# Projecting Q feature-major and gathering each head's rows by DMA

**Profiler page.** How to read it: one execution, slowest core, us unless ns; L and a number is a source line. 1 busy time by engine, 2 the same in 40 slices (tenths; PEclk the granted TensorE clock), 3 DMA queues, 4 the chain that set the end, 5 groups by cost and what they waited for, 6 DMA issues and landing times. The chain is left out here.

```text
span 1842.7 us, 31262 instructions
## 1 busy us (share of the span) xinstructions
PE 1709.6 (93%) x10912; PEld 1410.5 (77%) x10912; DVE 798.1 (43%) x2385; ACT 815.2 (44%) x2172; POOL 636.3 (35%) x857
## 2 busy tenths in 40 slices
PE   0889699999999999999999987999999999999998
PEld 0888578778777778777787765888888888888887
DVE  8996256655566655566655552111111111112111
ACT  5562265655566555556555553232323233232321
POOL 2564154443454444444444437820202020101110
PEclk9899899999999999999999997999999999999999
DMA  1342101111001110011110004310101010101010
GB/s 54 110 139 87 45 1 36 36 35 33 11 28 35 36 35 15 21 35 36 36 35 13 24 35 154 114 69 0 68 0 68 0 68 0 68 0 68 5 40 23
DMA packets 64313, 79.23 MB, mean 43 GB/s; under 512 B 4672, under 2 KB 38208, under 8 KB 64192
## 3 DMA queue, kind: packets, MB, share of 16 engines
q1 hardware_dynamic: 62032, 71.46, 11.6%
q10 hardware_dynamic: 2160, 6.23, 1.1%
HBM read 44.11 MB, written 33.55 MB: 42 GB/s over the span
## 5 line engine op out<-in xcount | busy, mean ns | idle before, releaser
L1123 DVE TENSOR_TENSOR g_lo<-g_raw,g_hi 128x512 fp32r<-128x512 f32 x128 | 98.2, 767 | 547.8 <-ACT g_hi L1115 547.8
L1112 ACT ACTIVATE g_raw<-up_bank,b 128x512 f32<-128x512 f32 x128 | 88.1, 688 | 499.8 <-PE up_bank L1143 499.8
L672 POOL TENSOR_SCALAR probs<-probs,recips 128x128 f32<-128x128 f32 (+1 forms) x512 | 209.4, 424 | 200.2 <-DVE recips L868 200.2
L752 ACT ACTIVATE probs<-probs,neg_max 128x128 f32<-128x128 f32 (+1 forms) x512 | 226.6, 446 | 12.3 <-DVE neg_max L863 11.2
L1141 PE MATMUL up_bank<-x_hi,up_hi 128*128 128x512 f32 x512 | 203.4, 397 | 12.0 <-POOL up_lo L1092 12.0
L1142 PE MATMUL up_bank<-x_lo,up_hi 128*128 128x512 f32 x512 | 203.1, 397 | 0.0
L1154 PE MATMUL out_bank<-down_lo,g_hi 128*128 128x512 f32 x512 | 202.4, 395 | 0.0
L1155 PE MATMUL out_bank<-down_hi,g_lo 128*128 128x512 f32 x512 | 202.3, 395 | 0.0
L1143 PE MATMUL up_bank<-x_hi,up_lo 128*128 128x512 f32 x512 | 202.0, 394 | 0.0
L1153 PE MATMUL out_bank<-down_hi,g_hi 128*128 128x512 f32 x512 | 201.9, 394 | 0.0
L442 PE MATMUL ypsum<-vt,wts 128*64 128x128 f32 x2048 | 125.6, 290 | 62.4 <-DVE wts L409 62.4
(11 more groups left out here) (169 smaller groups left out, 3380.1 us busy)
## 6 DMA issues: line engine op xcount, KB each, us to landing
mixed<-ystage SPq DMA_DIRECT2D x32, 256.0 KB, 2.0
h_sb<-mixed SPq DMA_DIRECT2D x32, 256.0 KB, 4.1
h_dram<-h_sb SPq DMA_DIRECT2D x16, 512.0 KB, 2.8
x_dram<-x_t SPq DMA_DIRECT2D x16, 512.0 KB, 3.7
x_raw<-x_dram SPq DMA_DIRECT2D x32, 256.0 KB, 5.7
res<-h_dram SPq DMA_DIRECT2D x8, 1024.0 KB, 5.7
out<-res SPq DMA_DIRECT2D x32, 256.0 KB, 2.1
wraw<-weights ACTq DMA_DIRECT2D x10, 512.0 KB, 4.4
```

Source lines behind the costliest of these rows:

```text
L672: ins = pool.tensor_scalar(probs[:, n % RING, cols], probs[:, n % RING, cols], recips[:, n, t:t + 1], 1.0, ALU.mult, ALU.mult)
L752: ins = act.activation(probs[:, n % RING, cols], probs[:, n % RING, cols], ACT.Exp, bias=neg_max[:, n, t:t + 1], scale=-1.0, accum_out=sum ...
```

**Starting point.**

| what | value |
|---|---|
| time, median of 3 runs | 1847.45 us (1845.75 to 1851.39) |
| profiled execution: its own time, its span | 1844.47 us, 1842.7 us |
| busy over the span: TensorE, weight loads, VectorE, ScalarE, GpSimd | 93%, 77%, 43%, 44%, 35% |
| TensorE busy in 470 to 520 us, in 620 to 670 us | 49.20 us, 46.91 us |
| granted TensorE clock there, as a share of full speed | 1.00 |
| TensorE idle ahead of the transposes of Q, until GpSimd's rotated Q | 24.8 us, 32 times |
| TensorE idle ahead of the transposes of normalised x | 31.4 us, 17 times |
| load of an image: from issue to landing, 690 to 800 us | 2.7 to 4.2 us, median 3.5 |

**Computes.**

```python
q = (x @ Wq).reshape(Bd, Sd, H, DH + D_ROPE)          # H 16, DH 32, D_ROPE 64, DIM 512
q_nope, q_rope = (q[..., :DH], q[..., DH:])
...
q_rope = _apply_rope(q_rope, cos[None, :, None, :], sin[None, :, None, :])
k_rope = _apply_rope(k_rope, cos[None, :, :], sin[None, :, :])
scale = 1.0 / jnp.sqrt(jnp.asarray(DH + D_ROPE, x.dtype))
scores = jnp.einsum('bqhd,bkhd->bhqk', q_nope, k_nope)
scores = scores + jnp.einsum('bqhd,bkd->bhqk', q_rope, k_rope)
...
attn = jax.nn.softmax(scores, axis=-1)
out = jnp.einsum('bhqk,bkhd->bqhd', attn, v).reshape(Bd, Sd, H * DH)
return out @ Wo
```

**Modification.** The Q weights are split into high and low parts in a new column order. Each projection of Q puts 128 features on the partitions, for all 256 tokens: QN makes the nope part of eight heads, and the new stage QR the rope part of four heads, as two halves of 32 features each. The rotation multiplies by tables laid out by feature, and adds, on the same engines as before. SyncE then copies the rows of each head from SBUF to SBUF into `q_t`, which now holds all 16 heads: eight transfers of 32 KB for each of four QR and two QN, 48 an image. Stage QT, its bank and its copies are gone. The places of the Q stages in `FILL` change.

```diff
@@ -69,6 +69,21 @@
         dve.wait_ge(sem, count[0])
 
     return link
+
+
+def weight_pieces(raw, split, chunk):
+
+    pieces = []
+    for half in range(2):
+        col = chunk * WCHUNK + half * 512
+        src, dst = raw[:, half * 512:half * 512 + 512], split[:, col:col + 512]
+        k, part = divmod(col // 512, 3)
+        if k < KD and part:
+            base = WQ + k * HEADS * DQK + HEADS * DH
+            src = src.rearrange("q (h i f) -> q h i f", i=2, f=ROPE // 2)
+            dst = split[:, base:base + HEADS * ROPE].rearrange("q (i h f) -> q h i f", i=2, f=ROPE // 2)[:, 8 * part - 8:8 * part]
+        pieces.append((src, dst))
+    return pieces
...
@@ -450,23 +465,23 @@
 EARLY = 4
 STEPS = HEADS + PT_LAG + 2
 FILL = {
-    4: [("QB", 0, 1), ("LOAD", 1, 0)],
+    4: [("LOAD", 1, 0), ("QR", 0, 3)],
     6: [("LNS", 1, 0)],
     7: [("LNR", 1, 0)],
     8: [("LNN", 1, 0)],
     10: [("XT", 1, 0)],
     11: [("XT", 1, 1)],
-    13: [("QN", 1, 0)],
+    13: [("QR", 1, 0)],
     14: [("CKV", 1, 0), ("KR", 1, 0)],
-    16: [("QN", 1, 1)],
-    17: [("QA", 1, 0)],
-    18: [("QA", 1, 1)],
+    16: [("QN", 1, 0)],
+    17: [("QR", 1, 1)],
+    18: [("QN", 1, 1)],
     20: [("V", 1, 0)],
     21: [("KRX", 1, 0)],
     22: [("KN", 1, 0), ("V", 1, 1)],
     STEPS: [("KN", 1, 1), ("WO", 0, 0), ("WO", 0, 1), ("LN2S", 0, 0)],
     STEPS + 1: [("LN2R", 0, 0), ("LN2N", 0, 0)],
-    STEPS + 2: [("QB", 1, 0)],
+    STEPS + 2: [("QR", 1, 2)],
     STEPS + 3: [("X2T", 0, 0), ("X2T", 0, 1)],
...
-        if step == 0:
-            before.append(("QT", ahead, 0))
-        if step % 2 == 1 and step < HEADS - 1:
-            before.append(("QT", ahead, (step + 1) // 2))
...
-        q_tok = sb("q_tok", [P, 2, TT, HEADS, DQK])
-        q_rot = sb("q_rot", [P, 2, 8, ROPE])
+        q_nope = sb("q_nope", [P, 2, 2, SEQ])
+        q_cos = sb("q_cos", [P, 2, 2, SEQ])
+        q_sin = sb("q_sin", [P, 2, 2, SEQ])
         k_t = sb("k_t", [DQK, HEADS, SEQ])
         v_sb = sb("v_sb", [P, 2, TT, HEADS * DH])
-        q_t = sb("q_t", [DQK, 2, 2, SEQ])
+        q_t = sb("q_t", [DQK, HEADS, SEQ])
...
+                    if stage == "QR":
+                        wait(sp, q_rope_ready, b, 4, n + 1)
+                        wait(sp, done["S"], b, HEADS, 4 * n + 4 - HEADS)
+                        for j in range(4):
+                            for i in range(2):
+                                sp.dma_start(q_t[32 * i:32 * i + 32, 4 * n + j, :],
+                                             q_cos[32 * j:32 * j + 32, n % 2, i, :]).then_inc(q_rope_in[n], 16)
+                    if stage == "QN":
+                        wait(sp, q_nope_ready, b, 2, n + 1)
+                        wait(sp, done["S"], b, HEADS, 8 * n + 8 - HEADS)
+                        for i in range(2):
+                            for j in range(4):
+                                sp.dma_start(q_t[ROPE:DQK, 8 * n + 4 * i + j, :],
+                                             q_nope[32 * j:32 * j + 32, n, i, :]).then_inc(q_nope_in[n], 16)
...
-            def add_rope(part, b, t):
-
-                wait(pool, rope_read, b, 4, 2 * part + t + 1)
-                q = q_tok[:, b[1] % 2, t, 8 * part:8 * part + 8, 0:ROPE]
-                pool.tensor_tensor(q, q, q_rot[:, t], ALU.add).then_inc(q_rope_ready, 1)
+            def add_rope(b, n):
+
+                wait(pool, rope_read, b, 4, n + 1)
+                pool.tensor_tensor(q_cos[:, n % 2], q_cos[:, n % 2], q_sin[:, n % 2], ALU.add).then_inc(q_rope_ready, 1)
...
+            for j in range(4):
+                rows = slice(32 * j, 32 * j + 32)
+                act.dma_start(cos_q[rows, :], rope_feat[0:32, :]).then_inc(tables_in, 16)
+                act.dma_start(sin_q[rows, :, :], rope_feat[ROPE:P, :].rearrange("(i f) s -> f i s", i=2)).then_inc(tables_in, 16)
             act.preload_act_table_set("natural_log_exp_and_others")
-            act.wait_ge(tables_in, 48)
+            act.wait_ge(tables_in, 160)
...
-                        wait(act, done["QT"], b, 8, -8)
-                        act.activation(q_tok[:, half, n, :, ROPE:DQK], ps[:].rearrange("q (h d) -> q h d", h=HEADS),
-                                       ACT.Copy).then_inc(q_nope_ready, 1)
+                        if b[1]:
+                            act.wait_ge(q_nope_in[n], 128 * b[1])
+                        act.activation(q_nope[:, n], ps[:].rearrange("q (i s) -> q i s", i=2), ACT.Copy).then_inc(q_nope_ready, 1)
...
-                    if stage == "QT":
-                        wait(act, done["QT"], b, 8, n + 1)
-                        wait(act, done["S"], b, HEADS, 2 * n - 2 if n >= 2 else 0)
-                        act.activation(q_t[:, n % 2], qt_bank[:], ACT.Copy).then_inc(qt_ready, 1)
...
-            def rotate(part, b, t, ps):
-
-                x = ps[:].rearrange("q (h d) -> q h d", h=8)
-                r = 2 * part + t
-                wait(dve, done["QA" if part == 0 else "QB"], b, 2, t + 1)
-                if part == 0:
-                    wait(dve, done["QT"], b, 8, -8)
-                wait(dve, q_rope_ready, b, 4, r - 1 if r >= 2 else 0)
-                dve.tensor_tensor(q_tok[:, b[1] % 2, t, 8 * part:8 * part + 8, 0:ROPE], x,
-                                  cos_sin[:, 0, t, :].unsqueeze(1).to_broadcast([P, 8, ROPE]), ALU.mult)
-                dve.tensor_tensor(q_rot[:, t].rearrange("q h (a d) -> q h a d", a=2),
-                                  x.rearrange("q h (a d) -> q h a d", a=2)[:, :, ::-1, :],
-                                  cos_sin[:, 1, t, :].rearrange("q (a d) -> q a d", a=2).unsqueeze(1).to_broadcast([P, 8, 2, ROPE // 2]),
-                                  ALU.mult).then_inc(rope_read, 1)
...
+            def rotate(b, n, ps):
+
+                x = ps[:].rearrange("q (i s) -> q i s", i=2)
+                wait(dve, done["QR"], b, 4, n + 1)
+                if n >= 2:
+                    dve.wait_ge(q_rope_in[n - 2], 128 * (b[1] + 1))
+                elif b[1]:
+                    dve.wait_ge(q_rope_in[n + 2], 128 * b[1])
+                dve.tensor_tensor(q_cos[:, n % 2], x, cos_q[:].unsqueeze(1).to_broadcast([P, 2, SEQ]), ALU.mult)
+                dve.tensor_tensor(q_sin[:, n % 2], x[:, ::-1, :], sin_q[:], ALU.mult).then_inc(rope_read, 1)
...
+            def rope_weight(k, n, i):
+                return weight(WQ + k * HEADS * DQK + (1 + i) * HEADS * DH + n * P, P)
...
-                    if stage in ("QN", "QA", "QB"):
-                        col = WQ + ("QN", "QA", "QB").index(stage) * 512
-                        last = three(ps[:], [(x_of(k, tile), weight(col + k * HEADS * DQK, 512)) for k in range(KD)])
+                    if stage == "QN":
+                        for i in range(2):
+                            last = three(ps[:, i * SEQ:(i + 1) * SEQ],
+                                         [(weight(WQ + k * HEADS * DQK + (2 * n + i) * P, P), x_of(k, slice(0, SEQ))) for k in range(KD)])
+                    if stage == "QR":
+                        wait(pe, xt_lo_ready, b, 2, 2)
+                        for i in range(2):
+                            last = three(ps[:, i * SEQ:(i + 1) * SEQ],
+                                         [(rope_weight(k, n, i), x_of(k, slice(0, SEQ))) for k in range(KD)])
...
-                    if stage == "QT":
-                        if n == 0:
-                            wait(pe, q_nope_ready, b, 2, 2)
-                        if n in (0, 4):
-                            wait(pe, q_rope_ready, b, 4, 2 if n == 0 else 4)
-                        wait(pe, qt_ready, b, 8, n)
-                        for h in range(2):
-                            for t in range(TT):
-                                last = pe.transpose(qt_bank[:, h, t * P:(t + 1) * P], q_tok[:, half, t, 2 * n + h, :], ident[:])
...
-                        wait(pe, qt_ready, b, 8, n // 2 + 1)
+                        if n % 4 == 0:
+                            pe.wait_ge(q_rope_in[n // 4], 128 * (b[1] + 1))
+                        if n % 8 == 0:
+                            pe.wait_ge(q_nope_in[n // 8], 128 * (b[1] + 1))
                         wait(pe, max_ready, b, HEADS, n - 1 if n >= 2 else 0)
-                        q = q_t[:, n // 2 % 2, n % 2, :]
+                        q = q_t[:, n, :]
                         pe.matmul(s_bank[n % 2][:, 0:P], q[:, 0:P], k_t[:, n, 0:P], start=True, stop=True)
                         last = pe.matmul(s_bank[n % 2][:, P:3 * P], q[:, P:SEQ], k_t[:, n, :], start=True, stop=True)
```

More of the change, by code:

```diff
@@ L192, in low_part @@
             def low_part(k):
[L193 to L196, removed]
+                pool.wait_ge(whi_ready, 2 * k + 2)
+                for (src, high), (_, low) in zip(weight_pieces(wraw[:, k % 2, :], whi, k), weight_pieces(wraw[:, k % 2, :], wlo, k)):
+                    pool.tensor_tensor(low, src, high.bitcast(F32), ALU.subtract).then_inc(wlo_ready, 1)
             low = 0
@@ L220, in high_part @@
```

(46 more changed lines are left out.)

**Outcome.** Run time went up by 4.6%.

The changed kernel takes 1930.72 us (median of 4 runs, 1928.54 to 1935.83) against 1846.6 us for the kernel before: a ratio of 1.0458, 95% interval 1.0431 to 1.0485, so 84 us slower. An image of attention takes 61.1 us in place of 55.45 (from one store of x2, the transposed input of the feed-forward layer, to the next), 5.65 us more. The store of the last image leaves at 1194.08 us in place of 1109.42, 84.7 us later: all of the loss lies ahead of it, nearly all in the loop over images, whose first normalised x comes 2.9 us later (203.3 in place of 200.4).

The account below looks back on a forecast made before the run. The prediction took TensorE as attention's limit, but a load delayed 5.0 us, less 0.8 slack and 2.6 given back, left some 1.5 us an image, 24 us in sixteen. It predicted 1866 us, between 1812 and 1905.

Parts of the forecast that it names:

- eight transfers of 0.6 us hold back the load by 5 us: SyncE's order: third rope group's transfers precede x2 store and next image's load, pushing the load back 5 us.
- 2.6 us of this is given back: Load-to-load cycle: four transpose groups and one wait for Q, no longer needed, return about 2.6 us an image.
- 0.8 us by slack: Between load and VectorE's statistics: spare time absorbing 0.8 us of the load's delay; rows read as about 0.7.
- about 1.5 us an image, 24 us: Attention loop: net loss left from 5.0 - 0.8 - 2.6, some 1.5 us an image, 24 us in sixteen.
- four transpose groups and a wait for the rotated Q: TensorE work and wait said to lie on the load-to-load cycle, about 2.6 us an image.
- at most 5.0 us an image to gain: TensorE in attention: removed Q transposes, 3.5 us, and waits for rotated Q, 1.5 us; 80 us in all.
- 24.8 us: TensorE's total further wait for the rotated Q in the kernel before, taken as 1.5 us an image.
- the projection in 256 columns costs the same: Q projection on TensorE: 144 matmuls of 256 columns at 0.12 us equal 72 of 512 at 0.23.
- The forecast's other side: SyncE issues 32-row transfers in 0.2 us or less, load on time: about half of 80 us gained, 1805 us; faster: 0.33.

**Why the prediction was wrong.**

The main cause of the 84 us is the place of eight small transfers in SyncE's order. They gather the third rope group and stand ahead of the store of x2 and the load of the next image; they keep SyncE for 4.95 us, the load is late by as much, and each image takes 61.1 us in place of 55.45. With the store and the load put ahead of them and all 48 transfers kept the kernel took 1839.7 us in place of 1930.7; with nothing but eight such transfers put into the kernel before it took 1943.8 in place of 1845.3. About 1.5 of the 5.65 us an image is TensorE's clock, which falls behind the wait.

- *Forecast: slower, because eight transfers of 0.6 us hold back the load by 5 us, VectorE stands at the statistics, and TensorE behind it.* Right in mechanism and in size: 0.59 us each (median), 4.95 us for eight, 5.11 us of idle VectorE, 6.14 us of idle TensorE. The Trainium skill (DMA: Bandwidth & Descriptors, Issuing engines are not separate DMA queues) calls the sequencer's time to start a transfer usually small relative to the transfer itself. Here it is not so small: 0.59 us of issue stands beside 1.9 us from issue to landing, and eight in a row, 4.95 us, keep SyncE for longer than one takes to land.
- *Forecast: 2.6 us of this is given back on the cycle from load to load, 0.8 us by slack (0.7 in its reading of the rows), so that about 1.5 us an image, 24 us, remain.* This step failed: 5.65 us remained. Before, 0.73 us lay between the start of the x2 store and the load; after, 5.87 us lie between the start of the eight and the load, 5.14 more. From the load to the first transposes of normalised x it took 10.93 us against 10.54, 0.39 more. From there to the next store, or to the eight that now stand in its place, it took 44.30 against 44.17, 0.13 more: nothing was given back.
- *Why nothing came back.* The forecast counted four transpose groups and a wait for the rotated Q on the cycle. Only three of the eight groups lie between the transposes of normalised x and the projection of the output, 1.3 us at the pace of 0.44; the others lie ahead of transposes of normalised x, which comes no sooner without them. And the clock, which the prediction left out, took most of those 1.3 us: after its 6 us of idle time TensorE ran at a granted clock of 0.52 for 5.7 us, 2.3 us of them in this part of the cycle. Where 24 matmuls added in the idle time kept the clock at 1.00, this part took 43.35 us, so that 0.8 us came back, and an image 59.6. Part of the rest went to a new wait of TensorE there, 0.27 us ahead of the projection of the output. The Trainium skill (TensorE: Matmul & The Clock Gate, Why this matters for your kernels) warns of idle gaps between bursts of matmuls for this reason; this trace agrees, with 0.52 against 1.00. The slack was also less: in one image of each run the statistics follow the load by 4.89 us when they wait for it, and by 5.02 before, 0.13 us and not 0.7.
- *Forecast: TensorE is the limit, so at most 5.0 us an image to gain, 3.5 of transposes and 1.5 of waits.* The waits were counted twice: 24.8 us, in the table of the kernel before too, holds the idle time of matmuls and of their weight loads; the matmuls alone waited 10.5 us, 0.66 an image. And TensorE's work is not the time even where it is busy for 97% of an image: with most of the transposes left out, 2.6 us an image by their pace, the kernel before gained 12 us and not 40; much of the rest came back as waits, 8 us more ahead of normalised x, 5 ahead of the transposes left and 4 ahead of the projection of the output.
- *Forecast: the projection in 256 columns costs the same.* Right: 0.12 us a matmul, and with the load moved ahead of the x2 store the same projection runs in images of 54.2 us.

The forecast's other side, about 1805 us if transfers issue in 0.2 us and the load keeps its time, was not reached either when the load was moved: 1839.7 with the load ahead of the eight, 1828.1 with the load ahead of the x2 store too.

**What to carry to other kernels.**

A transfer costs its issuing engine time in order, small ones too (here 0.59 us for 32 KB): count the transfers that come to stand ahead of the one transfer that a chain waits for, and put the latter first. Before crediting work taken off a busy engine, follow the cycle of one iteration (here from load to load) and credit only what lies on it. When a change leaves TensorE idle for some us in each iteration (here 6.1), look at the granted clock behind the wait and count what runs at half speed.

**What the runs showed of the hardware.**

- A transfer of 32 rows of 1 KB from SBUF to SBUF kept SyncE for 0.59 us (median of 512, 0.51 at least), as long as the 0.60 of one of 64 rows from HBM: half the rows did not issue faster. The 512 KB store of h (`h_dram<-h_sb`) kept it for 0.38 us: the bytes do not set the time of issue.
- In the changed kernel with 24 added matmuls an image, a wait of 1.80 us was followed by a granted clock of 0.50, though 5.7 us of matmuls at 1.00 stood right ahead of it. In other images of the run a wait of 1.91 us was followed by such a fall too, and one of 1.93 us was not: the length of a wait alone does not tell.
